# Ternary weights prepared in pieces during stage 3 and kept in DRAM; the first h tile interleaved with the end of the attention

**Trace summary.** How to read it: one execution, slowest core, us unless ns; L and a number is a source line. 1 busy time by engine, 2 the same in 40 slices (tenths; PEclk the granted TensorE clock), 3 DMA queues, 4 the chain that set the end, 5 groups by cost and what they waited for, 6 DMA issues and landing times.

```text
span 2098.5 us, 28262 instructions; the slowest of 8 cores (2066.5 to 2098.5 us)
## 1 busy us (share of the span) xinstructions
PE 1534.3 (73%) x8772; PEld 835.2 (40%) x8772; DVE 1131.3 (54%) x1730; ACT 1023.7 (49%) x1579; POOL 576.6 (27%) x425
## 2 busy tenths in 40 slices
PE   1765466877889698988888798213544899999995
PEld 0543332433345344544444354111213454545553
DVE  1322147666678667555465664256775738383712
ACT  1002214686588566436353634226773736565641
POOL 1323512122222300000112021343342360807074
PEclk9965566988899899999889899556665999999997
DMA  9997876477856896600000001506653000020112
GB/s 242 165 176 156 176 170 134 104 168 177 247 170 202 210 232 125 121 1 1 12 22 29 21 17 33 153 32 206 194 188 97 17 1 1 1 81 22 44 36 91
DMA packets 96370, 224.32 MB, mean 107 GB/s; under 512 B 9184, under 2 KB 45536, under 8 KB 92256
## 3 DMA queue, kind: packets, MB, share of 16 engines
q1 hardware_dynamic: 73936, 159.67, 25.9%
q0 software_dynamic: 15712, 53.86, 15.5%
q10 hardware_dynamic: 6576, 9.00, 2.5%
HBM read 238.43 MB, written 29.48 MB: 128 GB/s over the span
## 4 chain that ended last, share of the span: by engine, by line
PE 40%; DVE 16%; DMA 15%; ACT 13%; issue 12%; POOL 2%; DVEq 1%; ACTq 1%; POOLq 0%; SPq 0%
PE p4pm L1800 10%; PE psm L916 6%; DMA sbf<-sTe_i 5%; PE psm L1485 5%; PE psm L894 4%; PE psm L1480 3%; ACT p4acc L2013 3%; DVE p4acc L1892 2%; ACT p4c L2020 2%; DMA wst<-w2T_i 2%; PE p4pm L1788 2%; PE psvar L881 2%; DMA xqd<-xqb 2%; DMA xr<-xpre_i 2%; DMA xbin<-xpre_i 2%
## 5 line engine op out<-in xcount | busy, mean ns | idle before, releaser
L1788 PE MATMUL p4pm<-p4xq,p4w1q 128*128 128x416 bf16 (+1 forms) x1280 | 267.1, 366 | 118.9 <-DVE p4acc L1892 89.0
L684 POOL TENSOR_TENSOR tst<-tst,sbf 128x512 f32<-128x512 f32 x96 | 124.1, 1312 | 432.5 <-ACT tst L675 432.4
L1892 DVE SCALAR_TENSOR_TENSOR p4acc<-p4pm,cwm,p4acc 128x412 f32<-128x412 f32 (+1 forms) x320 | 187.2, 639 | 100.9 <-ACT p4acc L2013 100.9
L1788 PEld LDWEIGHTS p4pm<-p4xq,p4w1q 128*128 128x128 fp8e4 x1280 | 126.2, 103 | 258.0 <-issue 184.6
L1800 PE MATMUL p4pm<-p4ch,p4w2q 128*128 128x412 f16 (+1 forms) x1280 | 226.8, 336 | 0.0
L894 PE MATMUL psm<-xa,w2b 128*128 128x412 bf16 x960 | 187.6, 355 | 6.0 <-DVE Y L996 5.4
L916 PE MATMUL psm<-VB,w2b 128*128 128x412 bf16 x960 | 185.9, 352 | 7.3 <-ACT VB L1113 3.8
L1800 PEld LDWEIGHTS p4pm<-p4ch,p4w2q 128*128 128x128 fp8e4 x1280 | 123.9, 97 | 97.3
L2129 POOL TENSOR_TENSOR p4tmp<-p4c,p4s 128x824 f32<-128x824 bf16 (+1 forms) x80 | 138.5, 1757 | 54.0 <-ACT p4s L2027 36.5
L675 ACT ACTIVATE tst<-qb 128x512 f32<-128x512 int32 x96 | 55.5, 620 | 183.9 <-DMA sbf<-sTe_i 165.4
L894 PEld LDWEIGHTS psm<-xa,w2b 128*128 128x128 bf16 x960 | 95.9, 102 | 98.2 <-issue 32.8
(11 more groups left out here) (200 smaller groups left out, 2781.6 us busy)
## 6 DMA issues: line engine op xcount, KB each, us to landing
wst<-w1T_i SPq DMA_DIRECT2D x64, 512.0 KB, 8.1
wst<-w2T_i SPq DMA_DIRECT2D x64, 512.0 KB, 4.8
qb<-qTw_i SPq DMA_DIRECT2D x96, 256.0 KB, 6.5
sbf<-sTe_i SPq DMA_DIRECT2D x96, 256.0 KB, 7.2
xbin<-xpre_i POOLq DMA_DIRECT2D x16, 1024.0 KB, 24.1
xr<-xpre_i POOLq DMA_DIRECT2D x12, 1024.0 KB, 26.1
X<-xin_i SPq DMA_DIRECT2D x2, 4120.0 KB, 27.1
xspill<-X ACTq DMA_DIRECT2D x5, 1648.0 KB, 18.8
```

Of the source, the lines that this page charges most:

```text
L684: e.tensor_tensor(t, t, sbf[half_slot(j)][:], ALU.mult).then_inc(S["dqs"], 1)
L1788: mm = e.matmul(ps4[g % 4][:, 0:ow(t) + 4], w1q[:, ch * DH + hc * 128:ch * DH + (hc + 1) * 128], xq[t % 2][:, ch * TW:ch * TW + ow(t) + 4] ...
L1892: e.scalar_tensor_tensor(a, ps4[g % 4][:, 2 * k:2 * k + ow(t)], cwm[:, hc * 3 + k:hc * 3 + k + 1], a, ALU.mult, ALU.add).then_inc(S[f"p4t{ ...
```

**Timings so far.**

| | before |
|---|---|
| median of 3 runs | 2100.15 us (2095.55 to 2199.73) |
| the profiled execution, its time | 2100.34 us |
| its span (slowest core) | 2098.5 us |
| busy PE / DVE / ACT / POOL, of the span | 73% / 54% / 49% / 27% |
| first g matmul of stage 3's output projection (tile 0) | 913.2 us |
| start of the last matmuls of stage 3's output projection | 1318.5 us |
| first h matmul | 1433.5 us |
| last conv tap (DVE) of the first h tile starts | 1589.0 us |
| first matmul of the second h tile | 1615.3 us |

**Computes.**

```
def act_quant(x):
    scale = 127.0 / clip(max(abs(x), axis=-1), 1e-05)
    return clip(round(x * scale), -128, 127) / scale
def weight_quant(w):                       # ternary
    scale = 1.0 / clip(mean(abs(w)), 1e-05)
    return clip(round(w * scale), -1, 1) / scale
# stage 3, layer 1 attention (v filtered along the sequence, gated by u)
x = layernorm(x + (u * toeplitz(v)) @ Wo.T + bo + shortcut)
# stage 4, layer 1 ffn
h = act_quant(x) @ weight_quant(w1).T      # 1024 -> 4096
h = silu(depthwise_conv1d(h))              # 3 taps
y = act_quant(h) @ weight_quant(w2).T      # 4096 -> 1024
x = layernorm(x + y)
```

**Modification.** The 64 pieces of stage 4 become 128 pieces of 128x512, made during stage 3 by POOL (two operations) and ACT (one, to fp8), stored to DRAM (`wq8`), and read back by two transfers of 32 KB a partition. `slots()` says after which group of stage 3 each piece comes. What DVE did for the weights is gone. The operations at the end of the attention are spread over the 32 steps of the first h tile on PE, ACT and DVE (`tensor_tail`, `scalar_tail`, `vector_tail`). The write of X to DRAM goes from SyncE's queue to POOL's. The scratch for POOL's descriptors is set to 8192, and the buffers of stage 4 are laid out anew.

```diff
-    nc = bass.Bass("TRN2", target_bir_lowering=False)
+    nc = bass.Bass("TRN2", target_bir_lowering=False, dynamic_dma_scratch_size=8192)
...
+    wq8 = nc.dram_tensor("wq8", [128, 2 * DCH * DH], F8).ap()
...
+            wring = [sb(s2, f"wring{i}", [128, 512], F32) for i in range(4)]
+            w8 = [sb(s2, f"w8{i}", [128, 512], F8) for i in range(2)]
...
+        def slots():
+            out, i = {}, 0
+            for t in range(NT):
+                for j in range(40):
+                    if j < 32:
+                        n = int((j >= 12 and j % 2 == 0, j % 3 < 2)[t]) if t < 2 else int(
+                            11 <= j < 28 and (j % 2 == 1 or j in (12, 16, 20)))
+                    else:
+                        n = 2 if t < 2 or 34 <= j < 39 else 0
+                    n = min(n, 128 - i)
+                    out[t, j] = range(i, i + n)
+                    i += n
+            assert i == 128
+            return out
...
+        def gpsimd_wq(e, i):
+            w = wring[i % 4]
...
+            e.wait_ge(S[f"wl{i % 4}"], 16 * (i // 4 + 1))
+            k = 4 + i // 64
+            e.tensor_scalar(w[:], w[:], wsc[:, k:k + 1], MAGIC, ALU.mult, ALU.add).then_inc(S["p4wb"], 1)
+            e.wait_ge(S["p4wb"], 2 * i + 1)
+            e.tensor_scalar(w[:], w[:], MAGIC + 1.0, MAGIC - 1.0, ALU.min, ALU.max).then_inc(S["p4wb"], 1)
+
+        def scalar_wq(e, i):
+            e.wait_ge(S["p4wb"], 2 * i + 2)
+            if i >= 2:
+                e.wait_ge(S[f"wo{i % 2}"], 16 * (i // 2))
+            e.activation(w8[i % 2][:], wring[i % 4][:], AF.Copy, bias=-MAGIC, saturate=False).then_inc(S["p4wa"], 1)
+
+        def wq_reload(e, m):
+            for k in range(2):
+                e.wait_ge(S[f"wo{k}"], 16 * 32 * (m + 1))
+            e.wait_ge(S["p3mm"], 40 * (NT - 1) + 16 * (m + 1))
+            e.dma_start((w1q, w2q)[m][:], wq8[:, m * DCH * DH:(m + 1) * DCH * DH]).then_inc(S[f"p4w{m + 1}"], 16)
...
         def p3_sync(e):
...
+            for i in range(4):
                 wq_load(e, i)
+            for t in range(NT):
+                for j in range(40):
+                    for i in PIECE[t, j]:
+                        wq_store(e, i)
+                        if i + 4 < 128:
+                            wq_load(e, i + 4)
+                    if t >= 3 and 15 <= j < 23:
+                        sync_x_out(e, t - 3, j - 15)
+                    if t == NT - 1 and j == 24:
+                        wq_reload(e, 0)
...
         def p3_gpsimd(e):
+            for t in range(NT):
+                for j in range(40):
+                    if t >= 2 and j == 1:
+                        gpsimd_n3(e, t - 2)
+                        gpsimd_x_spill(e, t - 2)
+                    if t >= 2 and j == 29:
+                        gpsimd_x_mult(e, t - 2)
+                    for i in PIECE[t, j]:
+                        gpsimd_wq(e, i)
...
+        def vector_tail(e, i):
+            if i == 2:
+                vector_ln_var(e, LNE["3", NT - 1])
+            if 2 <= i < 6:
+                vector_ln_sub(e, LNE["3", NT - 1], 2 * (i - 2))
+                vector_ln_sub(e, LNE["3", NT - 1], 2 * (i - 2) + 1)
+            if i in (7, 11):
+                vector_x_max(e, 3 + (i - 7) // 4)
+            if i in (10, 14):
+                vector_x_scale(e, 3 + (i - 10) // 4)
+            if i == 21:
+                vector_x_ends(e, 4)
+            for t, a in ((2, 3), (3, 15), (4, 21)):
+                if a <= i < a + 4:
+                    vector_x_round(e, t, 2 * (i - a))
+                    vector_x_round(e, t, 2 * (i - a) + 1)
...
         def p4_sync(e):
...
+            e.wait_ge(S["p3gd"], 32 * NT)
             e.dma_start(cw[:], io["cw"].rearrange("p c t -> p (c t)")).then_inc(S["p3b"], 16)
             e.dma_start(cb4[:], io["cb"]).then_inc(S["p3b"], 16)
             p4_load(e, 0)
+            wq_reload(e, 1)
+            for ch in range(DCH):
+                sync_x_out(e, 2, ch)
             p4_load(e, 1)
+            for t in (3, 4):
+                for ch in range(DCH):
+                    sync_x_out(e, t, ch)
```

More of the change, by code:

```diff
@@ L272, in build_fused @@
             with scope() as s:
-                cqh = [sb(s, f"p4ch{i}", [128, 32 * OW], F16) for i in range(2)]
-            cq = [sb(s4, f"p4c{i}", [128, 32 * OW], BF16) for i in range(2)]
-            x3 = [sb(s4, "p4x30", [128, DCH * OW], F32)]
+                cqh1 = sb(s, "p4ch1", [128, 32 * OW], F16)
+            cq1 = sb(s4, "p4c1", [128, 32 * OW], BF16)
+            x3 = [sb(s4, f"p4x3{i}", [128, DCH * OW], F32) for i in range(2)]
+            tmp = [sb(s4, f"p4tmp{i}", [128, 2 * OW], F32) for i in range(3)]
+            sqb = sb(s4, "p4sq", [128, 4 * OW], BF16)
             sb(s4, "p4pad0", [128, 360], F32)
@@ L280, in build_fused @@
             cb4 = sb(s4, "cb4", [128, 32], F32)
-            cmx = sb(s4, "p4cmx", [128, 12], F32)
+            cmx = sb(s4, "p4cmx", [128, 16], F32)
             csum = sb(s4, "p4csum", [128, 8], F32)
-            amx = sb(s4, "p4amx", [128, 4 * OW], BF16)
-            sb(s4, "p4pad1", [128, 704], F32)
+            sb(s4, "p4pad1", [128, 1536], F32)
             w1q = sb(s4, "p4w1q", [128, DCH * DH], F8)
@@ L288, in build_fused @@
             with scope() as s:
[L289 to L292, removed]
+                cqh0 = sb(s, "p4ch0", [128, 32 * OW], F16)
+            cq0 = sb(s4, "p4c0", [128, 32 * OW], BF16)
+            cq, cqh = [cq0, cq1], [cqh0, cqh1]
+            amx = sb(s4, "p4amx", [128, 4 * OW], BF16)
+            absb = sb(s4, "p4abs", [128, 4 * OW], BF16)
             ytmp = sb(s4, "p4yt", [128, 2 * OW], F32)
-            sb(s4, "p4pad3", [128, 824], F32)
-            acc = sb(s4, "p4acc", [128, 4 * OW], F32)
             s2b = sb(s4, "p4s2", [128, OW], F32)
             inv2 = sb(s4, "p4inv2", [128, OW], F32)
-            wa = [sb(s4, f"wa{i}", [128, 1024], BF16) for i in range(3)]
-            absb = sb(s4, "p4abs", [128, 4 * OW], BF16)
             vr4 = sb(s4, "p4vr", [128, OW], F32)
             rs4 = sb(s4, "p4rs", [128, OW], F32)
+            sb(s4, "p4pad3", [128, 56], F32)
+            acc = sb(s4, "p4acc", [128, 4 * OW], F32)
+            ps_mu4 = ps(s4, "p4mu", [128, 512])
+            ps_e24 = ps(s4, "p4e2", [128, 512])
             ps4 = [ps(s4, f"p4pm{j}", [128, 512]) for j in range(4)]
@@ L1347, in tensor_x_max @@
             e.wait_ge(S["p3va"], var + 1)
+            if t:
+                e.wait_ge(S["x3e2"], t)
             for i in range(4):
@@ L1414, in vector_x_round, with sync_x_out, gpsimd_x_spill @@
                                    ALU.mult).then_inc(S["x3ts"], 1)
[L1416 to L1422, removed]
+        def sync_x_out(e, t, ch):
+            n = DCH * t + ch
+            e.wait_ge(S["x3ts"], n + 1)
+            e.dma_start(xqd[:, ch * NCOL + t * ST:ch * NCOL + (t + 1) * ST], xqb[n % 2][:]).then_inc(S[f"x3xo{n % 2}"], 16)
+        def gpsimd_x_spill(e, t):
             e.wait_ge(S["p3m3"], DCH * (t + 1))
@@ L1426, in sync_x_spill @@
                         ).then_inc(S[f"fsp2{t}"], 16)
-        def p3_sync(e):
[L1429 to L1435, removed]
-                wq_load(e, i)
[L1437 to L1440, removed]
+        def slots():
[12 more added lines that the diff above has]
+            return out
@@ new lines, in build_fused, with wq_at, wq_load @@
+        PIECE = slots()
+        def wq_at(i):
+            if i < 64:
+                return (i % 8) * DH + (i // 8) * 512
+            return DCH * DH + (i - 64) * 512
+        def wq_load(e, i):
+            if i >= 4:
+                e.wait_ge(S["p4wa"], i - 3)
+            if i < 64:
+                src = io["w1T"].rearrange("(c p) w -> p c w", p=128)[:, i % 8, (i // 8) * 512:(i // 8 + 1) * 512]
+            else:
+                src = io["w2T"].rearrange("(c p) w -> p c w", p=128)[:, (i - 64) // 2, (i % 2) * 512:(i % 2 + 1) * 512]
+            e.dma_start(wring[i % 4][:], src).then_inc(S[f"wl{i % 4}"], 16)
@@ new lines, in wq_store @@
+        def wq_store(e, i):
+            e.wait_ge(S["p4wa"], i + 1)
+            e.dma_start(wq8[:, wq_at(i):wq_at(i) + 512], w8[i % 2][:]).then_inc(S[f"wo{i % 2}"], 16)
+        def gpsimd_wq(e, i):
+            w = wring[i % 4]
+            if i == 0:
+                e.wait_ge(S["p4ws"], 3)
+            e.wait_ge(S[f"wl{i % 4}"], 16 * (i // 4 + 1))
[3 more added lines that the diff above has]
+            e.tensor_scalar(w[:], w[:], MAGIC + 1.0, MAGIC - 1.0, ALU.min, ALU.max).then_inc(S["p4wb"], 1)
@@ L1450, in p3_gpsimd @@
         def p3_gpsimd(e):
-            for t in range(3):
+            for t in range(NT):
[8 more added lines that the diff above has]
+            for t in (3, 4):
                 gpsimd_n3(e, t)
-                gpsimd_x_mult(e, t)
-            gpsimd_n3(e, 3)
-            gpsimd_n3(e, 4)
+                gpsimd_x_spill(e, t)
             gpsimd_x_mult(e, 3)
@@ L1504, in p3_tensor, with tensor_tail @@
             tensor_ln_mean(e, LNE["3", NT - 1])
```

(88 more changed lines are left out.)

5 lines of the change are left out of this document (1 added, 4 removed), and 2 rows, old and new, of the table SEMS.

**Predicted.** Nothing was seen as running full where the change acts; DVE's some 85 us stays there. 2100 us, less 140 saved in that stretch, plus 35 lost in stage 3, gave about 1995 us, range 1935 to 2050.

**Outcome.** New time over old: 0.9373, so faster.

The changed kernel takes 1966.43 us (median of 4 runs, 1965.87 to 2015.38); the one run of 2015.38 us is a disturbed one, with a lower clock on one die, and is left out of the comparison, as are the disturbed runs of the kernel before (2199.73 us is one). The ratio to the kernel before is 0.9373, with a 95% interval of 0.9345 to 0.94: 6.3% faster, 134 us. The profiled execution took 1965.87 us, its slowest core 1964.3 us.

A forecast was written before the change was run, and what follows sets the result against it.

The forecast's parts named there:

- one stretch: From stage 3's last matmuls to the last conv tap: 271 us becomes about 130, 140 saved.
- one term: Stage 3: POOL and ACT making the pieces stall ACT and run the PSUM ring dry, about 35 us lost.
- DVE's 80 us and the masks: Between stage 3 and the last conv tap: DVE's weight work, 64 pieces of 1.28 us, and all masks leave.
- 15 to start: After stage 3: the first h tile can start about 15 us later.
- 85 of DVE's own work: Same stretch: DVE keeps 38 us of conv taps and an estimated 45 us of tail and magnitudes, some 85 us.
- 30 of waits: Same stretch: 30 us added for waits, since the rounds need stores that queue behind the read of w2.
- 21 us of stores: Within the waits: stores queue behind the 4 MB read of w2, about 21 us at 198 GB/s.
- 3 us of POOL for a piece: Stage 3: POOL estimated at 1.5 us for 512 elements a partition, 3 us a piece, 385 us in all.
- POOL as the pace of the second tile: Stage 3, second tile: 38 pieces take 115 us of POOL in a tile of about 94 us.
- The strongest way to the other side: Stage 3: POOL at 4 us or more a piece, 510 us in 470; with stalled tail about 2110 us.

**Why the prediction was right, and where it was not.**

It forecast 1995 us (1935 to 2050); 1966.4 us were measured. The direction and the main cause were right, one stretch was given 23 us too much, and one term came out right by luck, with a wrong reason. Of the 29 us by which the forecast was too long, 24 lie in that stretch on the slowest core and 5 in stretches that it gave nothing.

**The main cause.** The kernel is faster because the ternary weights are no longer made while the first h tile runs. With seven eighths of that work left out of the kernel before, loads included, that tile shrank from 157.0 to 56.5 us and the kernel took 0.9548 of its time. The prediction took DVE's 80 us and the masks out of the stretch, and this step held. But it counted DVE alone, and the trace of the kernel before shows ACT to be as much a part: in the 157.3 us of the tile ACT was busy 113.8 us, 81.5 of them with masks, and DVE 108.9. DVE's taps waited 46.9 us for the conv operation that ACT did between masks, ACT's masks waited 36.2 us for DVE's pieces, and PE waited 67.8 us for the taps. Waits for loads were 8.8 us. What ACT's masks and DVE's pieces cost each by itself, no run isolates.

**The stretch from stage 3's last projection matmul to the end of the last tap.** The prediction had it fall from 271 to about 130 us: 15 to start, 85 of DVE's own work, 30 of waits. It fell to 107.4 (eight-core medians, from 275.7). The start took 9.1 us, and DVE was busy 85.3 of the 109 us around the stretch on the slowest core, as estimated; what is left of the 109 us, start and waits together, is 24 us where 45 were forecast. The term that failed is the 30 us of waits. I had put 21 us of stores behind the 4 MB read of w2; in the trace that read is issued at 1350.2 us and lands in 19.4 us, and the first store is issued at 1372.4, when it has landed. The rounds waited 3.3 us in all; most of DVE's idle time, 18.9 us, was the taps' wait for ACT's part of the conv, which the prediction did not name. The two transfers were never under way together; I had compared their sizes, not their times.

**The share of each part.** With the weights moved but the end of the attention kept ahead of the h tile, the two stretches (to the h tile, and the tile itself) took 128.2 us and the kernel 0.9461 of before's time, so the interleaving itself is worth 20.8 us. Of 275.7 us, seven eighths of the weight work and its loads account for 101.9 (173.8 left), the interleaving for 20.8, and the 45.6 between are the last eighth of the weight work and the new order of the serial part: maxima 8.5 us apart and not 25, x read back before its last stores have landed. In the kernel before, DVE spends 11.5 us on the first eight pieces, from 1421.6 to 1433.2 us, right ahead of the first h matmul; beyond that the 45.6 us were not taken apart. With its first weight loads issued behind the last stores, which I took for a part of them, the kernel before won nothing (1.0043).

**What stage 3 pays.** Forecast 35 us, measured 34.7 on the slowest core and 32.0 as a median: right in size, wrong in its reason, so the agreement is luck. I had 3 us of POOL for a piece, from a compare (3.2 us on average and 2.84 at least for 1024 elements a partition), another function with another output type, and so POOL as the pace of the second tile. POOL needed 1.43 us, was busy 183 us with pieces (98.9 + 83.9) and not 385, and waited 127.5 us for loads; the second tile lost 3.9 us, and more than half of the loss (19.6 us) sits in the last stretch between tiles. The runs show nearly all of it to be the pieces (without them stage 3 took 406.5 us, 0.9 more than before): 6.4 us by the loads, 24.7 us by POOL's and ACT's work. Of that, 8.7 us went when ACT got four output buffers in place of two. One such stop is plain in the trace: with a 1.6 MB write of X issued 3.4 us ahead of it a store took 11.3 us, ACT stood 8.93 us at a piece, and PE stood 8.93 us behind ACT's next silu. A part of the other 16 us is probably DVE, whose gate product takes 690 ns on average in the changed kernel and 599 ns with the loads alone; no run isolates it. The SBUF page of the Trainium skill ("SBUF — State Buffer", section "Who interferes with whom") says that a DVE operation with two SBUF inputs, or in a mode that uses two ports, and a GpSimd operation block each other on a shared port pair. The trace agrees: the product has two SBUF inputs, while the addition from PSUM (one SBUF input) takes 585 ns with the pieces and 586 without.

**The strongest way to the other side**, POOL needing 4 us or more a piece and so pacing every tile, did not come: a piece took it 1.43 us.

**What to carry to other kernels.**

Work that shares an in-order queue with a critical chain can cost more than its own time: in the h tile some 70 us of DVE's pieces and 80 us of ACT's masks made the tile 100 us longer, with each of the two queues waiting for the other. Moved into a stage where PE is the busiest engine, the work cost 31 us, and 8.7 of them went with two more output buffers; so give such work buffers enough to ride out one large transfer. When a merge of two phases is priced, take the busy time of the engine that both use most as the floor (DVE's 85 us here, 107 measured), and add a collision of transfers only if the timeline has them under way together.

**What the runs showed of the hardware.**

- POOL's cost per element varies more than twofold with the form of the operation. A multiply-add of 128x512 f32 to f32 in place with one tensor input took 773 ns and a min-max 657 ns (1.5 and 1.3 ns an element of a partition), the product of two f32 tensors of the same shape 1314 ns (2.6), but a compare of 128x1024 f32 to bf16 with one input 3234 ns (3.2, least 2.84 us). "GPSIMD Engine Reference" of the Trainium skill, section "Engine selection", has POOL about two times slower than VectorE with two inputs and near line rate with one; the product agrees with that (VectorE's product of two f32 tensors of 128x412 in SBUF takes 588 ns in the kernel before, 1.4 ns an element), and so, roughly, do the multiply-add and the min-max (VectorE's multiply by `ze`, f32 to bf16, takes 431 ns there, 1.0 ns an element). The compare does not.
- A single DVE operation can double beside POOL. In this stretch of the changed kernel the multiply of v by `ze` (one SBUF tensor, f32 to bf16) takes 0.43 us and then 0.86 us with POOL's pieces back to back; DVE first, then POOL:

```profile
938.63 0.43 DVE L1667 TENSOR_SCALAR g<-rg,ze 128x412 bf16<-128x412 f32 x1 [0.43 <-ACT rg L1593]
939.17 0.70 DVE L1669 SCALAR_TENSOR_TENSOR g<-rg,pe,g 128x206 bf16<-128x206 f32 x1
939.76 0.86 DVE L1667 TENSOR_SCALAR g<-rg,ze 128x412 bf16<-128x412 f32 x1
```

```profile
938.89 0.73 POOL L1474 TENSOR_SCALAR wring<-wring,wscale 128x512 f32<-128x512 f32 x1 [0.16 <-DMA wring<-w1T_i]
939.78 0.61 POOL L1476 TENSOR_SCALAR wring<-wring 128x512 f32<-128x512 f32 x1 [0.16 <-POOL wring L1474]
```

- A 64 KB store that lands in 2.1 us by the median took 11.3 us when a 1.6 MB write had been issued 3.4 us ahead of it from another queue, and a 256 KB load issued 0.4 us after that store landed as late. In the kernel before, DVE's wait of 13.9 us for stores behind such a write, 9.2 of them after the first store was issued, stayed when the 4 MB of loads ahead of the write were put behind the stores. No run left the write out, so that it holds the stores is argued from the traces, not shown.
